# Counting node degrees inside the first gather of a graph network, 16 columns per turn

## What was changed

The degree work leaves phase 2. In phase 3, each of the first 48 turns ends with the two matrices for 16 columns on VectorE and their 16 products on TensorE, with one buffer of each matrix in place of two; the last 14 columns follow after turn 52, and then the root, the transpose and the store of `dinv`. The window numbers that sort C writes now lie in a tile that outlives phase 2.

```diff
--- before.py
+++ after.py
@@ -113,12 +113,12 @@
-    def __init__(self, sp, sh, T, nchunks, key, rec, row, cw, cuts=()):
+    def __init__(self, sp, sh, T, nchunks, key, rec, row, cw, cuts=(), win=None):
         parts = P
         self.sh, self.parts, self.T, self.nchunks = sh, parts, T, nchunks
         self.cuts = [0, *cuts, T]
         self.key, self.rec, self.row, self.cw = key, rec, row, cw
-        self.win, self.pos = sp.sb("win", [parts, T]), sp.sb("pos", [parts, T])
+        self.win, self.pos = sp.sb("win", [parts, T]) if win is None else win, sp.sb("pos", [parts, T])
         self.mask = [sp.sb(f"mask{j}", [parts, T]) for j in range(2)]
         self.rank = [sp.sb(f"rank{j}", [parts, T]) for j in range(2)]
         self.tmp_i, self.tmp_j = self.mask[1].bitcast(I32), self.rank[1].bitcast(I32)
@@ -323,7 +323,7 @@
             self.attr = [sp.sb(f"attr{s}", [P, U, 4]) for s in range(S)]
             self.edge_added = sp.sem("edge_added")
-    def dve(self, nc, dve, it0, edge_terms):
+    def dve(self, nc, dve, it0, edge_terms, more_turns=0, more=None):
         turns = self.g.turns
@@ -336,7 +336,11 @@
                 self._sums(nc, dve, it0 + i, i, s, edge_terms)
         self._matrices(nc, dve, it0, 0, 0, edge_terms)
-        with dve.Fori(0, turns - 1) as i:
+        if more_turns:
+            with dve.Fori(0, more_turns) as i:
+                turn(i, False)
+                more(i)
+        with dve.Fori(more_turns, turns - 1) as i:
             turn(i, False)
         turn(turns - 1, True)
@@ -701,14 +705,14 @@
     COLS = 16
+    TURNS = E1T // COLS
+    REST = E1T - TURNS * COLS
     def __init__(self, sp, sh, win, place, out):
         self.sh, self.win, self.place, self.out = sh, win, place, out
-        self.pairs = E1T // (2 * self.COLS)
-        self.rest = E1T - self.pairs * 2 * self.COLS
         bf = mybir.dt.bfloat16
-        self.in_win = [sp.sb(f"in_win{j}", [P, self.COLS, NT], bf) for j in range(2)]
-        self.in_place = [sp.sb(f"in_place{j}", [P, self.COLS, P], bf) for j in range(2)]
+        self.in_win = sp.sb("in_win", [P, self.COLS, NT], bf)
+        self.in_place = sp.sb("in_place", [P, self.COLS, P], bf)
         self.low, self.dinv = sp.sb("low", [NT, P]), sp.sb("dinv", [NT, P])
         bank = sp.ps("bank", [P, 512])
         self.deg, self.col = bank[0:NT, 0:P], bank[:, P:P + NT]
@@ -718,25 +722,27 @@
         self.dinv_done, self.turned = sp.sem("dinv_done"), sp.sem("turned")
         self.stored = sp.sem("stored", dma=True)
-    def _hots(self, nc, t, j, n):
+    def hots(self, nc, dve, i, n):
         sh = self.sh
-        for to, numbers, of in ((self.in_win[j], sh.wincol, self.win), (self.in_place[j], sh.iota, self.place)):
+        dve.wait_ge(self.counted, START + i)
+        hold(dve)
+        for to, numbers, of in ((self.in_win, sh.wincol, self.win), (self.in_place, sh.iota, self.place)):
             m = to.shape[2]
             ins = nc.vector.tensor_tensor(
                 to[:, 0:n, :], numbers.rearrange("p (o m) -> p o m", o=1).to_broadcast([P, n, m]),
-                of[:, ds(t, n)].rearrange("p (t o) -> p t o", o=1).to_broadcast([P, n, m]), ALU.is_equal)
-        return ins
-
-    def dve(self, nc, dve):
-        sh, n = self.sh, self.COLS
-        with dve.Fori(0, self.pairs) as i:
-            for j in range(2):
-                dve.wait_ge(self.counted, START + i * 2 + (j + 1))
-                hold(dve)
-                self._hots(nc, i * (2 * n) + j * n, j, n).then_inc(self.made, 1)
-        dve.wait_ge(self.counted, START + self.pairs * 2 + 1)
-        self._hots(nc, self.pairs * 2 * n, 0, self.rest).then_inc(self.made, 1)
-        dve.wait_ge(self.counted, START + self.pairs * 2 + 3)
+                of[:, ds(i * self.COLS, n)].rearrange("p (t o) -> p t o", o=1).to_broadcast([P, n, m]), ALU.is_equal)
+        ins.then_inc(self.made, 1)
+
+    def count(self, nc, pe, i, n, first=False, last=False):
+        pe.wait_ge(self.made, START + i + 1)
+        for c in range(n):
+            ins = nc.tensor.matmul(self.deg, self.in_win[:, c, :], self.in_place[:, c, :], start=first and c == 0,
+                                   stop=last and c == n - 1)
+        ins.then_inc(self.counted, 1)
+
+    def dve_end(self, nc, dve):
+        sh = self.sh
+        dve.wait_ge(self.counted, START + self.TURNS + 1)
         link = Chain(dve, self.link)
         link(nc.vector.tensor_scalar(self.low, self.deg, 1.0, None, ALU.min))
         nc.vector.tensor_scalar(self.dinv, self.deg, 1.0, None, ALU.max).then_inc(self.some_done, 1)
@@ -746,25 +752,7 @@
         dve.wait_ge(self.turned, START + 1)
         link(nc.vector.tensor_copy(sh.dinv_col, self.col))
-    def pe(self, nc, pe):
-        n = self.COLS
-        nc.tensor.sem_inc(self.counted, 2)
-
-        def pair(i, first, last):
-            for j in range(2):
-                pe.wait_ge(self.made, START + i * 2 + (j + 1))
-                for c in range(n):
-                    ins = nc.tensor.matmul(self.deg, self.in_win[j][:, c, :], self.in_place[j][:, c, :],
-                                           start=first and j == 0 and c == 0, stop=last and j == 1 and c == n - 1)
-                ins.then_inc(self.counted, 1)
-        pair(0, True, False)
-        with pe.Fori(1, self.pairs) as i:
-            pair(i, False, False)
-        pe.wait_ge(self.made, START + self.pairs * 2 + 1)
-        for c in range(self.rest):
-            ins = nc.tensor.matmul(self.deg, self.in_win[0][:, c, :], self.in_place[0][:, c, :],
-                                   start=False, stop=c == self.rest - 1)
-        ins.then_inc(self.counted, 1)
+    def pe_end(self, nc, pe):
         pe.wait_ge(self.dinv_done, START + 1)
         nc.tensor.transpose(self.col, self.dinv, self.sh.ident[0:NT, 0:NT]).then_inc(self.turned, 1)
@@ -1538,6 +1526,7 @@
         cwA = take(1, NC1).bitcast(I32)
         recA, recC = take(P, E1T, RA), take(P, E1T, RC)
         rowA, rowC = take(P, E1T).bitcast(I32), take(P, E1T).bitcast(I32)
+        winC = take(P, E1T)
         recD, rowD = sb("recD", [P, E2T, RD]), sb("rowD", [P, E2T], I32)
         scatA = Scatter(Space(nc, whole, [], "scatA"), E1T, rowA, recA, listA, E1R or P)
@@ -1675,19 +1664,16 @@
         def place_first(space):
             norm = Norm(space("norm"), sh, x0, normed=xn0, depth=1)
             with ExitStack() as psum:
-                sortC = Sort(space("sortC"), sh, E1T, NC1, dst_sb, recC, rowC, cwC)
-                deg = Degree(space("deg"), sh, sortC.win, recC[:, :, 1], dinv)
+                sortC = Sort(space("sortC"), sh, E1T, NC1, dst_sb, recC, rowC, cwC, win=winC)
                 sortD = Sort(space("sortD"), sh, E2T, NC2, to_sb, recD, rowD, cwD)
                 with nc.Block() as block:
                     @block.sync
                     def _(sp):
                         norm.sp(nc, sp)
-                        deg.sp(nc, sp)
                     @block.scalar
                     def _(act):
                         norm.act(nc, act)
-                        deg.act(nc, act)
                     @block.gpsimd
                     def _(pool):
@@ -1698,13 +1684,11 @@
                     def _(dve):
                         norm.dve(nc, dve)
                         sortC.dve(nc, dve)
-                        deg.dve(nc, dve)
                         sortD.dve(nc, dve)
                     @block.tensor
                     def _(pe):
                         sortC.pe(nc, pe)
-                        deg.pe(nc, pe)
                         sortD.pe(nc, pe)
@@ -1713,11 +1697,13 @@
             edges = sp_.sb("edges", [P, NC1, RA])
             g = Gather(space("gather"), NC1, edges, RA, xn0, D)
             a = Aggregate(space("agg"), sh, g, edges, cwA, sh.agg, True)
+            deg = Degree(space("deg"), sh, winC, recC[:, :, 1], dinv)
             here, zeroed = sp_.sem("here", dma=True), sp_.sem("zeroed")
             with nc.Block() as block:
                 @block.sync
                 def _(sp):
                     sp.dma_start(edges.rearrange("p c w -> p (c w)"), lanes(listA)).then_inc(here, 16)
+                    deg.sp(nc, sp)
                 @block.scalar
                 def _(act):
@@ -1726,6 +1712,7 @@
                     with act.Fori(0, g.turns) as i:
                         for s in range(S):
                             g.act_set(nc, act, i, i, s)
+                    deg.act(nc, act)
                 @block.gpsimd
                 def _(pool):
@@ -1739,14 +1726,25 @@
                     dve.wait_ge(zeroed, START + 1)
                     dve.wait_ge(here, 16)
                     hold(dve)
-                    a.dve(nc, dve, 0, False)
+                    a.dve(nc, dve, 0, False, deg.TURNS, lambda i: deg.hots(nc, dve, i, deg.COLS))
+                    deg.hots(nc, dve, deg.TURNS, deg.REST)
+                    deg.dve_end(nc, dve)
                 @block.tensor
                 def _(pe):
                     nc.tensor.sem_inc(g.used, AHEAD)
```

(11 more changed lines are left out.)

## The program it belongs to

```python
# block 1: messages = x[col] * edge_weight; agg = segment_sum(messages, row); two dense layers
# block 2: mixture of 8 experts
# block 3:
deg = segment_sum(ones(n_edges), col, num_segments=n)     # how often a node is a target
dinv = where(deg > 0, deg ** (-0.5), 0.0)
norm = dinv[row] * dinv[col]
for l in range(5):
    msg = norm[:, None] * (h[row] + edge_fea)
    agg = segment_sum(msg, col, num_segments=n)
    ...
# block 4: graph attention as the router of 4 experts
```

## Where the time went without the edit

| what | us |
|---|---|
| median of 3 runs | 15055.56 |
| profiled execution, its own time | 14981.9 |
| span of its profile | 14980.2 |
| VectorE busy in the span | 6488.1 (43%) |
| TensorE busy in the span | 7974.9 (53%) |
| GpSimd busy in the span | 7686.8 (51%) |
| first index copy of phase 3 to its last addition | 1441.2 to 2717.3 |
| one-hot matrices of the degrees, 49 + 49 operations, busy | 47.3 + 111.6 |
| products of the degrees, 768 + 14, busy | 91.4 + 1.7 |
| GpSimd's 832 gather issues of phase 3: busy, idle before them | 789.9, 616.8 |
| of that idle time, ended by the index copy of ScalarE | 387.2 |

### Its profile

The page is one execution under the profiler, slowest core; times in us unless marked ns, Lnnn a source line. Parts: engine busy times, 40 slices in busy tenths (PEclk is TensorE's granted clock), DMA queues, the critical chain, the costliest instruction groups (busy, mean ns, idle before and its releaser), DMA issues. The chain is left out here.

```text
span 14980.2 us, 160056 instructions
## 1 busy us (share of the span) xinstructions
PE 7974.9 (53%) x35753; PEld 5693.7 (38%) x35754; DVE 6488.1 (43%) x18462; ACT 1868.9 (12%) x5175; POOL 7686.8 (51%) x7808
## 2 busy tenths in 40 slices
PE   0020555342169677655545555555546555676489
PEld 0020444231046344434443444344424443233356
DVE  7374444111035555444434444344434443566732
ACT  0000000010011100010001000100010001786211
POOL 5784666545720466646664666466646662563000
PEclk9999677575589787777766766676667776897599
DMA  1000222111000333223321333133313331100000
GB/s 54 20 1 17 86 86 85 45 53 33 2 15 17 106 85 85 71 61 88 87 79 55 87 87 86 51 87 87 88 47 87 87 88 44 8 7 4 0 30 17
DMA packets 481822, 833.37 MB, mean 56 GB/s; under 512 B 180121, under 2 KB 318686, under 8 KB 480734
## 3 DMA queue, kind: packets, MB, share of 16 engines
q0 software_dynamic: 327584, 673.89, 17.2%
q1 hardware_dynamic: 154173, 158.83, 3.3%
HBM read 751.88 MB, written 86.72 MB: 56 GB/s over the span
## 5 line engine op out<-in xcount | busy, mean ns | idle before, releaser
L305 POOL DMA_INDIRECT p_layers_place<-nodesC,p_layers_idx x4160 | 3953.4, 950 | 2648.6 <-issue 1298.3
L380 PE MATMUL p_layers_bank<-p_layers_hots,p_layers_place 128*128 128x128 f32 x16640 | 3363.8, 361 | 2986.9 <-issue 1534.2
L380 PEld LDWEIGHTS p_layers_bank<-p_layers_hots,p_layers_place 128*128 128x128 f32 x16640 | 2857.5, 255 | 3584.9 <-issue 2396.7
L366 DVE TENSOR_TENSOR agg<-agg,p_layers_bank 128x256 f32 x4160 | 1752.3, 421 | 3963.5 <-remote 1964.4
L475 PE MATMUL p_ffn_y<-p_ffn_w,p_ffn_hid 128*128 128x256 f32 x3528 | 833.4, 396 | 713.1 <-issue 674.1
L260 POOL DMA_INDIRECT listA<-h x782 | 938.0, 1199 | 342.6 <-issue 237.6
L305 POOL DMA_INDIRECT p_gather_rows<-xn,p_gather_idx x832 | 789.9, 949 | 616.8 <-ACT p_gather_idx L299 387.2
L260 POOL DMA_INDIRECT listC<-h x782 | 783.0, 1001 | 571.2 <-issue 241.6
L353 DVE TENSOR_SCALAR p_layers_hots<-iota,p_msg_edges 128x128 f32<-128x128 f32 x4160 | 959.4, 300 | 184.7 <-issue 141.2
L475 PEld LDWEIGHTS p_ffn_y<-p_ffn_w,p_ffn_hid 128*128 128x128 f32 x3528 | 694.5, 198 | 863.9 <-issue 730.0
L380 PE MATMUL p_agg_bank<-p_agg_hot,p_gather_rows 128*128 128x128 f32 x3328 | 678.0, 370 | 604.1 <-DVE agg L366 415.2
(11 more groups left out here) (331 smaller groups left out, 7865.5 us busy)
## 6 DMA issues: line engine op xcount, KB each, us to landing
p_layers_place<-nodesC,p_layers_idx POOLq DMA_INDIRECT x4160
nodesC<-p_layers_hots SPq DMA_DIRECT2D x35, 520.0 KB, 3.1
nodesC<-p_layers_hots SPq DMA_DIRECT2D x35, 390.0 KB, 2.7
p_gather_rows<-xn,p_gather_idx POOLq DMA_INDIRECT x832
p_ffn_acc<-x SPq DMA_DIRECT2D x14, 896.0 KB, 5.1
x<-p_ffn_acc SPq DMA_DIRECT2D x14, 896.0 KB, 4.1
listA<-h POOLq DMA_INDIRECT x782
listC<-h POOLq DMA_INDIRECT x782
```

The source lines that it names most:

```text
L305: nc.gpsimd.indirect_dma_start(out=self.rows[s][:, u, :], out_offset=None, in_=self.table, in_offset=bass.IndirectOffsetOnAxis(ap=self.idx ...
L366: nc.vector.tensor_tensor(to, to, prod, ALU.add).then_inc(self.added[u], 1)
L380: ins = nc.tensor.matmul(self.bank[u][:, f * P:(f + 1) * P], self.g.rows[s][:, u, f * P:(f + 1) * P], self.hot[s][:, u, :], start=True, st ...
```

## Forecast, written ahead of the run

VectorE was taken to end the sorting stage, while in gather turns neither VectorE nor TensorE was full. Terms -155.7 + 96 + 8 = -52 us gave 15004 us, range 14925 to 15100.

## Timing with the edit

Run time stayed within half a per cent, up by 0.13%.

The kernel after takes 15084.28 us (median of 34 runs, 15035.40 to 15126.16), the kernel before 15063.43 us (median of 34 runs, 15023.77 to 15102.01). The ratio is 1.0013, with a 95% interval of 1.0007 to 1.0020: about 21 us slower. The profiled execution of after took 15091.99 us, its span is 15090.2 us.

The account below looks back on a forecast made before the run.

Parts of the forecast that it names:

- Cost in the gather: Gather stage, 48 turns with degree work: 2 of some 6 us show in each turn, 96 us added.
- The comparison with the layers: Later gathers: first-layer turns with edge terms take only 0.7 us more; second-layer turns with another TensorE product stay at 24.4 us.
- Saving in the sorting stage: Sorting stage: degree work holds VectorE from 934.07 to 1089.77 us, so taking it out saves 155.7 us.
- VectorE ends the sorting stage: Sorting stage: VectorE's last operation starts at 1433.5 us, GpSimd's last scatter at 1300.3; without the matrices GpSimd finishes earlier too.
- The rival with 244 us: Gather turns: VectorE's 3.25 and GpSimd's 1.84 us all add to the loop, 244 us, giving 15152 us; slower had chance 0.16.
- The last part: End of the gather stage: last columns, root, transpose and store add about 8 us.

Follow-up runs that it names:

- second trace of before: The kernel before, unchanged, profiled once more on another chip: 15193.81 us, clearing of the sums at 1544.0 us, gather stage 1300.9 us.

## Afterwards

### Why the prediction was wrong

The main cause of the measured outcome: two nearly equal terms cancel, and the cost was forecast too small. The sorting stage (from the start of phase 2 to the clearing of `agg` that opens phase 3) got shorter: with the degrees moved and their work in the turns left out, the clearing came 138.2 us earlier than in a trace of before from the same chip. The gather stage (from the clearing to the first scatter of list C) grew by 145 to 164 us: 1445.5 us after the change, against 1300.9 and 1281.8 us in two traces of before. That is +6 to +26 us, and the medians differ by 20.9 us; the stages are single traces from different chips, so the sum is no exact account. The gather grew because TensorE, at the end of each of 48 turns, had to wait for matrices that VectorE starts only after the turn's last sums. With the same work and TensorE counting a turn's columns one turn later, from a second buffer, so that it doesn't wait, the gather stage took 1287.4 us, as without the work, and the kernel ran at 0.9952 of before in place of 1.0013.

- **Cost in the gather, forecast 96 us (2 of some 6 us of each turn): this is the step that failed.** A turn went from 24.4 to 27.7 us, 3.3 us in place of 2, or 158 us. The forecast put VectorE's 3.25 us, the stretched GpSimd issues and TensorE's wait into one share, of about a third, with no row behind it. Apart they are: VectorE's matrices with the stretched issues and no products 0 us (gather stage 1300.9 us, as in before); products with no wait for matrices some 24 us in one trace (1332.9 against 1308.7 us without either), which is little above the 19 us between two traces of before; both with the wait in between 137 to 164 us; both without the wait nothing (1287.4 us, where a kernel with the gather unchanged took 1282.5 on the same chip).
- **The comparison with the layers was misread.** The forecast took comfort from later gathers, where edge terms cost 0.7 us a turn and another TensorE product nothing. Those show that the turn has room for work. They say nothing of a serial stretch across two engines: last sums, then 3.25 us on VectorE, then 1.9 us on TensorE, and only then the next turn's first set, whose rows had landed already. The longer TensorE holds them, the later the index buffers come back and the longer GpSimd stands: 260 us in 1000 us of after, 120 with the count a turn later (207 in the second trace of before, where no issue is stretched).
- **Saving in the sorting stage, forecast 155.7 us: too large, and near by luck.** On one chip it was 138.2 us. Two things that the forecast did not have work against each other there: the degree work took 171.0 us in that chip's trace of before, and sort C started 32.9 us later once the degrees were gone. In all five traces with the degrees moved it starts at 477.7 to 487.0 us, in the two of before at 431.2 and 454.1, because the slow pace of the normalization beside the scatters begins sooner; why stays open. The forecast also took one trace as typical, and it was not: its profiled execution was 74 us under the median of the first three runs of before. If that difference lay ahead of the clearing, as a second trace suggests, the median of the 34 runs would have it at 1519 us in place of 1437.7 and the saving on that chip would be 115 us; that is an estimate. Of the 73 us between the forecast of -52 us and the measured +21 us, then, 18 to 40 us would be this term and most of the rest the gather.
- **VectorE ends the sorting stage: right, but what holds it back was missed.** The forecast had VectorE simply work through its list, and GpSimd finish earlier without the matrices beside it. But GpSimd's last scatter started at 1196.0 us after the change and at 1196.2 us in the second trace of before, where the degree matrices came behind the scatters. VectorE is busy 31% of the time while GpSimd scatters; with the scatters left out sort C took 220.6 us in place of 740.9, and the gather stage began at 982.9 us. In the sorts and the degrees, only from 840 to 1102 us of the first trace did VectorE run without gaps beside the scatters, and there it stretched the scatters instead, to 2.78 us each under the degree matrices. The Trainium skill, page "SBUF — State Buffer", section "SBUF: two separate sides", calls the pair of ports that VectorE and GpSimd share "an exclusive lock, not a bandwidth split". The traces agree in so far as one engine waits while the other works; whether the ports are the reason no run here shows. VectorE's gaps of up to 3.93 us are longer than any single scatter issue beside them (0.95 to 1.69 us), and no run shows why.
- **The rival with 244 us** named VectorE's 3.25 us and GpSimd's 1.84 us of each turn as what would add to the loop. Its size was too large and its parts were wrong: those two alone added nothing, and what costs is that TensorE waits for the first of them.
- **The last part, forecast 8 us: right.** From the last sum of the gather to the first scatter of list C it is 2.2 us before (2717.3 to 2719.5) and 10.1 us after (2839.2 to 2849.3), 7.9 us more.

### What to carry to other kernels

Room on every engine of a loop is room for work, not for a dependency. Where work is added to a pipelined loop on two engines, try handing it over a turn late, with a second buffer, so that the consumer finds it ready; here that took the gather stage from 1445.5 to 1287.4 us, with the same work. Ahead of trusting one profile as the base of a sum, compare the profiled execution's own time with the timed runs: a trace that lies below all of them may hold a stretch that others don't have, and a second trace of the same kernel tells.

### What the runs showed of the hardware

VectorE's sort and GpSimd's indirect DMAs disturb each other in two patterns at the same program. In one, VectorE has gaps of 0.94 to 3.93 us ahead of its operations and a step of sort C (two windows) takes 22.4 us, while GpSimd's issues are little stretched (437.06 us for 402 of them, 1.09 us each, against a median of 0.96). In the other, VectorE runs without gaps (6.7 us a step) and GpSimd's issues are stretched more (65.38 us for 48, 1.36 us each, from 848 to 928 us of the first trace). Without GpSimd's scatters sort C takes 220.6 us, beside them 740.9. One of two traces of before changed from the first pattern to the second in the middle of sort C, and its stage ended 106 us earlier than that of the other trace, five times the net effect of the change. In the gather, the indirect DMA issues are stretched by VectorE's degree matrices in the same way (854.1 us for 832 of them against 789.9), and that cost the stage nothing (1300.9 us with and without it).
